# Layer norm of a two-layer graph kernel: from four GpSimd-scaled steps over the whole input to four pieces scaled by ScalarE, with the input loaded between the first adjacency blocks

**Trace summary.** One profiled execution on the slowest core, in us unless ns is written; L12 is line 12 of the kernel. 1 busy time (PEld: TensorE's weight loads), 2 busy tenths in 40 slices (PEclk: granted clock), 3 DMA queues, 4 the chain that ended last, 5 costly groups with the idle time before them and its releaser, 6 DMA issues.

```text
span 1064.1 us, 13949 instructions
## 1 busy us (share of the span) xinstructions
PE 941.4 (88%) x4354; PEld 433.6 (41%) x4354; DVE 827.5 (78%) x1280; ACT 549.2 (52%) x355; POOL 157.4 (15%) x108
## 2 busy tenths in 40 slices
PE   0255868797989899999999999999999999999997
PEld 0112323343434444444444444444444444445554
DVE  7577899999999999997979696958948395135543
ACT  1646665777676767665666665536545172000000
POOL 2999102010110102010101010202010020100000
PEclk9877989899999999999999999999999999999999
DMA  8555799999898898988888787875939476000011
GB/s 335 222 197 197 274 360 352 355 340 372 331 346 349 342 367 326 366 340 313 329 305 343 289 352 287 334 289 200 402 113 379 168 280 272 1 20 30 30 39 41
DMA packets 40220, 281.71 MB, mean 265 GB/s; under 512 B 4464, under 2 KB 4720, under 8 KB 6768
## 3 DMA queue, kind: packets, MB, share of 16 engines
q1 hardware_dynamic: 40176, 281.17, 68.8%
HBM read 276.96 MB, written 4.19 MB: 264 GB/s over the span
## 4 chain that ended last, share of the span: by engine, by line
PE 61%; DMA 12%; DVE 8%; POOL 8%; issue 6%; ACT 5%; DVEq 0%; SPq 0%; ACTq 0%
PE bank_first L725 23%; PE bank_sum L718 21%; PE bank_sum L733 15%; DMA adj_ring<-adj_dram 11%; POOL acc L425 6%; ACT f_ring L366 4%; DVE adj_ring L499 4%; PE bank_z L710 1%; POOL h_parts L433 1%; DVE unpacked L478 1%; DVE folded L505 1%; PE bank_first L710 1%; DVE folded_twice L505 1%; DVE packed L505 0%; DMA acc<-x_dram 0%
## 5 line engine op out<-in xcount | busy, mean ns | idle before, releaser
L499 DVE SCALAR_TENSOR_TENSOR adj_ring<-adj_ring 128x2048 f32<-128x2048 f32 x256 | 591.0, 2322 | 119.4 <-ACT f_ring L366 117.8
L725 PE MATMUL bank_first<-f_ring,h_parts 128*128 128x512 fp8e4 x2048 | 539.0, 391 | 115.3 <-POOL h_parts L433 69.3
L366 ACT ACTIVATE f_ring<-adj_ring 128x2048 fp8e4<-128x2048 f32 x256 | 484.9, 1908 | 213.6 <-DMA adj_ring<-adj_dram 193.2
L725 PEld LDWEIGHTS bank_first<-f_ring,h_parts 128*128 128x128 f16 x2048 | 202.0, 100 | 379.9 <-issue 164.9
L733 PE MATMUL bank_sum<-f_ring,x_parts 128*128 128x512 fp8e4 x896 | 257.3, 379 | 0.0
L718 PE MATMUL bank_sum<-unpacked,x_parts 128*128 128x512 fp8e4 x1152 | 256.5, 379 | 0.0
L718 PEld LDWEIGHTS bank_sum<-unpacked,x_parts 128*128 128x128 f16 x1152 | 112.7, 98 | 132.6
L440 POOL TENSOR_SCALAR neigh<-neigh 128x512 f32<-128x512 f32 x16 | 41.2, 2573 | 747.4 <-ACT x_parts L342 747.4
L733 PEld LDWEIGHTS bank_sum<-f_ring,x_parts 128*128 128x128 f16 x896 | 87.6, 98 | 105.8
L541 DVE TENSOR_SCALAR unpacked<-packed 128x128 uint32 (+3 forms) x368 | 71.4, 267 | 53.4 <-PE bank_sum L718 53.2
L393 ACT ACTIVATE f_ring<-f_ring 128x512 f32<-128x512 f32 x16 | 10.1, 630 | 122.0 <-DVE f_ring L558 122.0
(11 more groups left out here) (42 smaller groups left out, 172.9 us busy)
## 6 DMA issues: line engine op xcount, KB each, us to landing
adj_ring<-adj_dram SPq DMA_DIRECT2D x256, 1024.0 KB, 5.0
acc<-x_dram SPq DMA_DIRECT2D x4, 1024.0 KB, 7.8
adj_ring<-x_dram SPq DMA_DIRECT2D x1, 4096.0 KB, 12.2
out_dram<-adj_ring SPq DMA_DIRECT2D x16, 256.0 KB, 2.0
w_sb<-w_dram SPq DMA_DIRECT2D x1, 64.0 KB, 18.2
b_sb<-b_dram SPq DMA_DIRECT2D x1, 64.0 KB, 18.6
```

What stands on the lines that cost most here:

```text
L366: nc.scalar.activation(f8ring[:, p % F8_SLOTS, half * CHUNK:(half + 1) * CHUNK], ring[:, c % SLOTS, :], ACT.Copy, scale=ONE8, saturate=Fal ...
L499: nc.vector.scalar_tensor_tensor(out=word, in0=word, scalar=1.0, in1=word, op0=ALU.is_equal, op1=ALU.not_equal, accum_out=strays[:, bass.d ...
L725: last = nc.tensor.matmul(bank_first[:, :], part[:, g * GT + t, :], f8_tile(p % F8_SLOTS, t), start=p == 0 and t == 0 and part is h_hi, st ...
```

**Timings so far.**

- median of 3 runs: 1067.42 us
- lowest, highest run: 1063.51, 1068.16 us
- span of the profiled execution: 1064.1 us
- busy in the span: PE, DVE, ACT, POOL: 941.4, 827.5, 549.2, 157.4 us
- adjacency loads: 256 of 1 MiB
- mean DMA rate over the span: 265 GB/s

**Reference program.**

```python
def _layernorm(x, axis=-1, eps=1e-05):
    m = jnp.mean(x, axis=axis, keepdims=True)
    v = jnp.var(x, axis=axis, keepdims=True)
    return (x - m) / jnp.sqrt(v + eps)
h = jnp.maximum(_layernorm(x), 0.0)        # x: 8192 x 128, adj: 8192 x 8192, 0 or 1
x1 = swish((adj @ h) @ W + b)
x2 = swish((adj @ x1) @ W + b)
return x + x2
```

**Modification.** Layer norm's statistics are worked out in four pieces of 16 tiles, one per load of x, and each has its own root, reciprocal and shift. Scale, shift and Relu of a tile become one ScalarE activation, with scale and bias read per partition from SBUF; the GpSimd scaling and the Relu pass over a piece go. GpSimd keeps `low_part`. The factor 256 of the f16 parts and the 1e-5 move into the Sqrt's scale and bias, which takes two small VectorE instructions out. On ScalarE, `high_part(p)` now stands ahead of the two conversions of position p, and the roots of pieces 1 to 3 stand behind `high_part` at p = 0, 2 and 4. On VectorE, statistics 0 and 1 stand ahead of the first check, scales 1 and statistics 2 behind position 0's first fold, scales 2 and statistics 3 behind position 2's, and scales 3 behind position 4's. SP issues x loads 0 and 1, chunks 0 and 1, x load 2, chunks 2 and 3, x load 3, and then w, b and the rest.

```diff
+GPL = LOAD_T // LN_T
+        eps = sb("eps", [P, 1], f32)
@@ SP
-            for i in range(X_LOADS):
+            def load_x(i):
                 sp.dma_start(x_stage[:, i * LOAD_T:(i + 1) * LOAD_T, :],
                              x_v[:, i * LOAD_T:(i + 1) * LOAD_T, :]).then_inc(x_loaded[i], 16)
+            load_x(0)
+            load_x(1)
...
                 for c in range(CH):
+                    if first and c in (2, 4):
+                        load_x(1 + c // 2)
@@ ScalarE
+            def piece_root(k):
+                s = slice(k * LOAD_T, (k + 1) * LOAD_T)
+                sc.wait_ge(ln_vars, k + 1)
+                nc.scalar.activation(ln_c[:, s], ln_b[:, s], ACT.Sqrt, bias=eps[:, :],
+                                     scale=1.0 / PART_SCALE ** 2).then_inc(ln_roots, 1)
             def high_part(i):
+                if i % GPL == 0:
+                    sc.wait_ge(ln_scales, i // GPL + 1)
+                for t in range(i * LN_T, (i + 1) * LN_T):
+                    last = nc.scalar.activation(x_stage[:, t, :], x_stage[:, t, :], ACT.Relu,
+                                                bias=ln_n[:, t:t + 1], scale=ln_r[:, t:t + 1])
+                last.then_inc(h_fp32, 1)
                 s = slice(i * LN_T, (i + 1) * LN_T)
-                sc.wait_ge(h_scaled, i + 1)
-                nc.scalar.activation(x_stage[:, s, :], x_stage[:, s, :], ACT.Relu).then_inc(h_fp32, 1)
                 sc.wait_ge(h_fp32, i + 1)
                 nc.scalar.activation(h_hi[:, s, :], x_stage[:, s, :], ACT.Copy).then_inc(h_high, 1)
...
                 for p in range(GR):
-                    if first and p == 0:
-                        ln_root(ln_vars, ln_roots)
+                    if first:
+                        if p == 0:
+                            piece_root(0)
+                        high_part(p)
+                        if p % GPL == 0 and p // GPL + 1 < X_LOADS:
+                            piece_root(p // GPL + 1)
                     for half in range(2):
...
-                    if first:
-                        high_part(p)
@@ GpSimd
-            po.wait_ge(ln_scales, 1)
-            scale_rows(x_stage, 0, h_scaled)
             for i in range(LN_PIECES):
-                if i + 1 < LN_PIECES:
-                    scale_rows(x_stage, i + 1, h_scaled)
                 low_part(i)
@@ VectorE
+            def piece_variances(k):
+                s = slice(k * LOAD_T, (k + 1) * LOAD_T)
+                ve.wait_ge(x_loaded[k], 16)
+                for t in range(k * LOAD_T, (k + 1) * LOAD_T):
+                    last = nc.vector.bn_stats(stats[:, t, :], x_stage[:, t, :])
...
+            def piece_scales(k):
+                s = slice(k * LOAD_T, (k + 1) * LOAD_T)
+                ve.wait_ge(ln_roots, k + 1)
+                nc.vector.reciprocal(ln_r[:, s], ln_c[:, s]).then_inc(ln_inverted, 1)
+                ve.wait_ge(ln_inverted, k + 1)
+                nc.vector.scalar_tensor_tensor(out=ln_n[:, s], in0=ln_n[:, s], scalar=-0.5, in1=ln_r[:, s],
+                                               op0=ALU.mult, op1=ALU.mult).then_inc(ln_scales, 1)
...
                 if first:
-                    statistics(x_stage, PART_SCALE, x_loaded, ln_steps, ln_vars, ln_roots, ln_scales)
+                    piece_variances(0)
+                    piece_scales(0)
+                    piece_variances(1)
                 for p in range(GR):
...
                     if not is_direct(stage, p):
                         pack_1(stage, r, p)
+                    if first and p in (0, 2, 4):
+                        piece_scales(p // 2 + 1)
+                        if p < 4:
+                            piece_variances(p // 2 + 2)
```

More of the change, by code:

```diff
@@ L170, in graph_block @@
         ln_roots = sem("ln_roots")
+        ln_inverted = sem("ln_inverted")
         ln_scales = sem("ln_scales")
-        h_scaled = sem("h_scaled")
         h_fp32 = sem("h_fp32")
@@ L493, in statistics @@
                                                op0=ALU.mult, op1=ALU.mult).then_inc(scales, 1)
+            def piece_variances(k):
[3 more added lines that the diff above has]
+                    last = nc.vector.bn_stats(stats[:, t, :], x_stage[:, t, :])
+                last.then_inc(ln_steps, 1)
+                ve.wait_ge(ln_steps, 3 * k + 1)
+                nc.vector.tensor_tensor(ln_a[:, s], stats[:, s, 1], stats[:, s, 4], ALU.subtract)
+                nc.vector.tensor_tensor(ln_n[:, s], stats[:, s, 1], stats[:, s, 4], ALU.add)
+                nc.vector.tensor_tensor(ln_b[:, s], stats[:, s, 2], stats[:, s, 5], ALU.add)\
+                  .then_inc(ln_steps, 1)
+                ve.wait_ge(ln_steps, 3 * k + 2)
+                nc.vector.scalar_tensor_tensor(out=ln_a[:, s], in0=ln_a[:, s], scalar=0.25, in1=ln_a[:, s],
+                                               op0=ALU.mult, op1=ALU.mult).then_inc(ln_steps, 1)
+                ve.wait_ge(ln_steps, 3 * k + 3)
+                nc.vector.scalar_tensor_tensor(out=ln_b[:, s], in0=ln_b[:, s], scalar=1.0 / U,
+                                               in1=ln_a[:, s], op0=ALU.mult, op1=ALU.add)\
+                  .then_inc(ln_vars, 1)
+            def piece_scales(k):
[5 more added lines that the diff above has]
+                                               op0=ALU.mult, op1=ALU.mult).then_inc(ln_scales, 1)
             def check(rb, c):
@@ L614, in _ @@
             nc.vector.memset(ones[:, :], 1.0)
+            nc.vector.memset(eps[:, :], EPS / PART_SCALE ** 2)
             nc.vector.memset(tops[:, :], 0.0).then_inc(flag_steps, 1)
```

**Effect.** The edit saved 2.6% of the run time.

The changed kernel takes 1040.78 us (median of four runs, 1035.89 to 1042.67) against 1067.79 us before (median of four, 1063.51 to 1069.93). The ratio is 0.974, 95% interval 0.970 to 0.978. Forecast was 1044.2 in a range of 1031 to 1052. The profiled execution took 1042.67 us; its span is 1040.9 us where that of before was 1064.1.

A forecast was written before the change was run, and what follows sets the result against it. GpSimd's scaling passes were taken to bound row block 0; with VectorE next, check 15 ends at 83.9 and 23.2 us are saved, so span 1064.1 becomes 1040.9, plus 3.3 gives 1044.2 us, range 1031 to 1052.

The forecast's parts named there:

- What bounded the kernel: Row block 0: GpSimd is the path, with 64 scaling passes taking 66.7 us and eight low parts another 17.4.
- the sum: Third check of row block 1 at 90.3 instead of 113.53, 23.2 us saved; span 1040.9, plus 3.3 gives 1044.2.
- Until the first check: Start of row block 0: statistics, root 1 and chunk 0's conversion let the first check start at 17.5 instead of 21.57.
- the bound of 1.0: Before the first check: a piece's five small statistics instructions cost at least some 1.0 us, at most 1.39; 1.2 taken.
- Row block 0 on VectorE: Checks and folds 43.7 us, statistics 2 and 3 8.6, scales 2.4: check 15 ends at 72.2 without disturbance.
- The low parts' stalls: VectorE in row block 0: five instructions delayed beside GpSimd's low parts, 2.34 us each, 11.7 in all; check 15 ends at 83.9.
- ScalarE's rows: New activation in high_part: 0.31 us per row, a group 7.3 us, chunk 15 checked at 71.9 at the earliest, ahead of VectorE.
- The threshold of 0.50 us: Row activation in high_part: ScalarE sets the end of row block 0 only if a row takes over 0.50 us.
- low parts that miss VectorE: Rival, row block 0: low parts fall on bn_stats or gaps, check 15 ends at 72.2, gain 34.9, time 1032.5; chance 0.22.
- dear rows: ScalarE's row activation at the dearer estimate of 0.39 us; the low-parts-miss rival then gives 1037 instead of 1032.5.
- the gain is given back: Rival, after row block 0: the DMAs become the limit; at the extreme the time stays 1067; chance 0.04.
- a sign of being wrong: Profile after: the prediction is wrong if, among other signs, the stretch behind row block 0 is longer than before.

The follow-up runs named there:

- The activation alone: Changed kernel with statistics of all 64 tiles ahead and x loads as before, keeping the one ScalarE activation per tile; 1047.69 us, 0.982 of before.
- the pieces alone: Changed kernel with GpSimd scaling the rows and ScalarE taking Relu of a piece again, keeping pieces and interleaved loads; 1058.01 us, 0.989 of before.
- the kernel with zeros: Changed kernel with GpSimd writing zeros to h_lo in place of the low part's subtraction; 1037.71 us, 0.973 of before.
- with half of the rows as well: Changed kernel with GpSimd writing zeros to h_lo and ScalarE scaling only every second tile; 1031.51 us, 0.966 of before.
- half of the rows: Changed kernel with ScalarE scaling only every second tile, the other 32 going on as raw x; 1042.86 us, 0.977 of before.
- the three comparisons with the changed kernel: Changed kernel timed beside before three times, the second without edit, the third in five rounds; 1040.78, 1039.27 and 1043.39 us.

**Why the prediction was right, and where not.**

- **What bounded the kernel**: held. The activation alone, which takes out the scaling passes, gives 20.6 of the 26.3 us; the pieces alone give 8.7. The single gains sum to 29.3, more than the whole: the pieces let ScalarE start 10 us sooner, but then VectorE, not ScalarE, sets the end. Two readings were off, and the sum uses neither: in the earlier trace rows VectorE was busy 78.7 us, not far less than GpSimd's 84, so it is the chain that names GpSimd; and the low part that ends at 102.2 is the last but one, the last running from 102.33 to 104.90 beside TensorE.
- **Until the first check**: 17.5 forecast, 16.89 measured. Five small instructions cost 0.8 rather than 1.2 us (8.91 to 9.70), under the bound of 1.0, and from there to statistics 1 it took 0.8 rather than 1.1 (to 10.46). The path missed a little too: statistics 1 were done at 14.47, but ScalarE was still at high part 0 until 14.86, so root 1 and the first conversion (14.96) waited for ScalarE's own work, not for the statistics.
- **Row block 0 on VectorE**: too dear by 2.0 us. Statistics 2 with its scales lasts 4.3 us (21.95 to 26.26) where I had 5.1, and so does statistics 3; scales 3 take 0.36 instead of 0.8. With the 0.6 ahead of the first check and the 0.1 at the stalls these are most of the 3.1 us between the forecast third check, 90.3, and 87.24.
- **The low parts' stalls**: 11.7 forecast, 11.6 measured, by luck, as two misses cancel: six stalls instead of five, of 1.93 instead of 2.34 us. Three of before's five were longer, 2.74 to 2.79, where by the timeline the fold began while a scaling pass ran and waited through the low part as well (fold at 78.32, low part 79.11 to 81.23); without the passes a low part costs 1.93. The rule of the Trainium skill's "SBUF — State Buffer", section "Who interferes with whom", agrees with the runs in three parts: two-input instructions, even of 0.17 us, wait; those with one input, bn_stats and the reciprocal, do not; and a GpSimd write without a read (0.95 us) stalls nothing.
- **ScalarE's rows**: the step that missed. I took 0.31 us for the lone activation by the fit through activations without operands; it took 0.386 back to back. The estimate by the Trainium skill's "ScalarE: Activation LUTs", section "What ACT_TABLE_LOAD costs", was 0.39, and agrees. ScalarE's group is 7.8 to 8.0 us, not 7.3, and where ScalarE sets the end, in the kernel with zeros, chunk 15 is checked at 76.3, 4.4 us later than the 71.9 given (76.8 by that estimate). In the changed kernel it hardly showed, since VectorE ended at 80.7. The threshold of 0.50 us was not reached.
- **The rivals**: low parts that miss VectorE were priced at 1032.5, or 1037 with dear rows; the kernel with zeros took 1037.7, and with half of the rows as well 1031.5. That the gain is given back fell: it stands at 26.3 at the third check and still at check 40 (153 us). Behind that the profiles alone do not decide. From the third check to the end of the span they give 953.7, 951.3 and 953.5 us, against 950.6 in the one profile of before, and a longer stretch was named as a sign of being wrong. But over all executions the gain is 26.2 us, as the next point shows, give or take some 2 us, so a loss of 1 or 2 us is neither shown nor excluded, and one much larger is out.
- **The sum**: 23.2 us forecast, 26.3 gained by the third check. The spans of the first two profiles differ by 23.2 too, but by luck. Every execution's time is 1.7 to 1.9 us above its span, so the profile of before stands for some 1065.9 us, 2.0 below the mean of the 22 executions of before in the three comparisons with the changed kernel (1067.9); that of the changed kernel, 1042.7, is 1.0 above the mean of its 14 (1041.7). Between these means lie 26.2 us. The medians differ by 27.0, 29.8 and 24.5 us. So of the 3.3 us that the forecast added to the span some 1.8 belong to every execution, and the rest was one profile's chance.

**What to carry to other kernels.**

When the engine at the bound changes, list what the next two engines have to do in that stretch before estimating the gain: here they stood 4 us apart, and relieving one alone bought at most that. A GpSimd pass that reads SBUF beside a VectorE full of two-input instructions was paid for by VectorE here; if VectorE can do the same pass in less than the stall (1.13 against 1.93 us), move it there. Shortening an engine with slack can cost time (2.5 us at the third check with half of the rows), as it shifts what it releases onto worse places.

**What the runs showed of the hardware that was not expected.**

The wait at GpSimd's low part does not grow with VectorE's instruction: a 128x16 addition that takes 0.19 us lost 1.68, a 128x512 fold of 0.68 us lost 1.93, and both began their work only as the pass ended (they end at 15.41 and 41.32, the passes at 15.37 and 40.78). And eight GpSimd scaling passes took 3.5 us beside single-input VectorE work and 13.4 beside work mostly with two inputs.
